# Second attention of a convolution and attention block: the weighted sums of two key steps done together

## The diff under test

The odd steps no longer issue sums. At the even steps the sums of the two steps before are issued back to back. The logits, the maxima and their order among each other stay; the sums of the last step of a block (`sums(g, KT - 1)`) stay where they were.

```diff
--- before.py
+++ after.py
@@ -1599,7 +1599,8 @@
                         for part, share in enumerate(((some + 2) // 3, (some + 1) // 3, some // 3)):
                             if part < 2:
                                 logits(g, 2 * kt + part)
-                            else:
+                            elif kt % 2 == 0:
+                                sums(g, kt - 2)
                                 sums(g, kt - 1)
                             for _ in range(share):
                                 maxima(ahead)
```

## The computation

```python
def _L1_attn_ref(x, Wq, Wk, Wv, Wo, bo):
    B, N, D = (2, 1024, 128)
    H, DH = (8, 16)
    SCALE = DH ** (-0.5)
    b, n, _ = x.shape            # here 4 images, 3136 tokens each
    q = x @ Wq
    k = x @ Wk
    v = x @ Wv
    split = lambda t: t.reshape(b, n, H, DH).transpose(0, 2, 1, 3)
    q, k, v = (split(q), split(k), split(v))
    sim = jnp.einsum('bhid,bhjd->bhij', q, k) * SCALE
    attn = jax.nn.softmax(sim, axis=-1)
    out = jnp.einsum('bhij,bhjd->bhid', attn, v)
    out = out.transpose(0, 2, 1, 3).reshape(b, n, H * DH)
    return out @ Wo + bo
```

## The kernel as it stood

| | |
|---|---|
| time, median of 3 runs | 1476.71 us (1475.29 to 1476.96) |
| profiled execution: time | 1475.77 us |
| profiled execution: span of the slowest core | 1474.0 us |
| TensorE matmul busy | 1338.0 us (91%) |
| VectorE busy | 1043.9 us (71%) |
| ScalarE busy | 931.9 us (63%) |
| logits of the maxima, matmuls (L1548) | 240.8 us |
| logits for the weights, matmuls (L1563) | 199.5 us |
| sums, matmuls (L1575) | 175.7 us |
| reductions to maxima, VectorE (L1663) | 385.6 us |
| exponentials, ScalarE (L1686) | 308.6 us |
| first and last matmul of the sums start at | 900.6 and 1340.0 us |

### Profiler output for the unedited kernel

One profiled execution on the slowest core, in us unless ns is written; L12 is line 12 of the kernel. 1 busy time (PEld: TensorE's weight loads), 2 busy tenths in 40 slices (PEclk: granted clock), 3 DMA queues, 4 the chain that ended last, 5 costly groups with the idle time before them and its releaser, 6 DMA issues. The chain is left out here.

```text
span 1474.0 us, 26520 instructions; the slowest of 8 cores (1467.3 to 1474.0 us)
## 1 busy us (share of the span) xinstructions
PE 1338.0 (91%) x10152; PEld 695.2 (47%) x10152; DVE 1043.9 (71%) x1912; ACT 931.9 (63%) x1444; POOL 215.6 (15%) x194
## 2 busy tenths in 40 slices
PE   3599639999999999999977599999999999989999
PEld 2455316666666666666645213333333333323444
DVE  5699746666766666766736597898898888833664
ACT  2499727777777777777734105666667666686552
POOL 4744322112112112112133000000000000000000
PEclk9799969999999999999989658999999999998999
DMA  9568597666766666665408850000000000000000
GB/s 234 222 196 237 174 207 170 155 161 146 172 142 160 157 156 151 154 159 143 114 10 191 202 134 1 6 1 6 2 5 7 1 18 17 1 6 28 6 6 12
DMA packets 136135, 150.12 MB, mean 102 GB/s; under 512 B 61920, under 2 KB 131496, under 8 KB 134600
## 3 DMA queue, kind: packets, MB, share of 16 engines
q1 hardware_dynamic: 135144, 147.64, 40.2%
q10 hardware_dynamic: 864, 0.77, 0.2%
HBM read 58.06 MB, written 31.31 MB: 61 GB/s over the span
## 5 line engine op out<-in xcount | busy, mean ns | idle before, releaser
L1663 DVE TENSOR_REDUCE maxima_of_parts<-max_ps 128x1 f32<-128x448 f32 x686 | 385.6, 617 | 49.1 <-PE max_ps L1548 42.2
L1686 ACT ACTIVATE weights<-s_ps 128x768 f32<-128x768 f32 (+1 forms) x400 | 308.6, 822 | 148.1 <-PE s_ps L1563 147.8
L1548 PE MATMUL max_ps<-k_stack,q_stack 96*128 96x448 bf16 (+1 forms) x728 | 240.8, 381 | 7.8 <-PEq L1176 7.4
L938 DVE CUSTOM_DVE_ANT_1 minus_logits<-logits_ps,bias_table 128x784 f32<-128x784 f32 x196 | 190.0, 970 | 33.0 <-PE logits_ps L817 32.9
L1563 PE MATMUL s_ps<-q_stack,k_stack 99*128 99x384 bf16 (+1 forms) x800 | 199.5, 335 | 6.7 <-ACT weights L1686 6.1
L1052 ACT ACTIVATE probs<-minus_logits,minus_max 128x784 f32<-128x784 f32 x196 | 185.2, 945 | 8.5 <-DVE minus_max L938 2.0
L1575 PE MATMUL sums_ps<-weights,values 128*32 128x384 f32 (+1 forms) x1600 | 175.7, 511 | 0.3 <-ACT weights L1686 0.3
L840 PE MATMUL turned_ps<-identity_w,probs 128*128 128x128 f32 x1176 | 169.1, 280 | 0.3 <-DVE probs_turned L706 0.3
L706 DVE COPY probs_turned<-turned_ps 128x512 f32<-128x512 f32 x196 | 115.6, 590 | 67.5 <-PE turned_ps L840 66.6
L840 PEld LDWEIGHTS turned_ps<-identity_w,probs 128*128 128x128 f32 x1176 | 128.8, 141 | 50.5 <-issue 43.0
L1548 PEld LDWEIGHTS max_ps<-k_stack,q_stack 96*128 96x128 bf16 (+1 forms) x728 | 66.9, 97 | 178.9 <-DVE maxima_of_parts L1663 133.4
(11 more groups left out here) (219 smaller groups left out, 1515.3 us busy)
## 6 DMA issues: line engine op xcount, KB each, us to landing
k_window_stack<-k_window_parts SPq DMA_DIRECT2D x294, 196.0 KB, 3.6
scratch_samples<-samples_sb SPq DMA_DIRECT2D x8, 2401.0 KB, 10.8
samp<-scratch_samples SPq DMA_DIRECT2D x49, 392.0 KB, 3.5
off_w_taps<-in_off_w_taps SPq DMA_DIRECT2D x14, 504.0 KB, 5.3
bias_table<-in_bias_table SPq DMA_DIRECT2D x1, 5408.0 KB, 40.2
q_window_stack<-scratch_qw_parts SPq DMA_DIRECT2D x42, 112.0 KB, 3.6
k_stack<-scratch_k_parts SPq DMA_DIRECT2D x42, 112.0 KB, 5.0
patch<-in_patches SPq DMA_DIRECT2D x4, 882.0 KB
```

Of the source, the lines that this page charges most:

```text
L938: dve.tensor_tensor_reduce(out=logit[:, g].rearrange("p (h r c) -> p h r c", h=2, c=RS), in0=wide_bank("logits", n, g)[:, :, 0:HS].rearran ...
L1548: last = pe.matmul(bank[size * place_of:size * place_of + size, 0:ROWT], qs[u][0:KD, j, first:first + size], ks[u][0:KD, j, keys], start=T ...
L1663: dve.tensor_reduce(most[:, half, i, kc:kc + 1], bank[:, 0:ROWT], AX.X, ALU.max).then_inc(max_out, 1)
L1686: act.activation(prob[:, k % RING, :, 0:width], sps[s % 2][:, :, 0:width], ACT.Exp, scale=float(HC ** -0.5)).then_inc(weights_ok, 1)
```

## Forecast, written ahead of the run

TensorE sets the pace, but doubled sums would leave VectorE dry, with three maxima banks, and ScalarE in the last block; +14, -5 and +5 us gave +14, taken as 12: 1489 us, range 1474 to 1500.

## Measured

The kernel now needs 1.8% more time.

| | before | after |
|---|---|---|
| time, median of 4 runs each | 1476.53 us (1475.29 to 1476.96) | 1503.95 us (1500.77 to 1504.84) |
| profiled execution: time | 1475.77 us | 1500.77 us |
| profiled execution: span of the slowest core | 1474.0 us | 1499.0 us |
| loop, first to last matmul of the logits `s_ps`, mean of 8 cores | 463.5 us (462.7 to 464.2) | 488.2 us (485.4 to 489.6) |

The ratio of the times is 1.0183 (95% interval 1.0166 to 1.0201): 27 us slower. The profiled executions differ by 25.0 us, and the loop alone by 24.7 us.

The account below looks back on a forecast made before the run.

Parts of the forecast that it names:

- The main cause: Behind doubled sums: 2.2 us without a maximum, banks hold 1.6 us; VectorE dry about 0.6 us per pair, before 0.36.
- The saving of a switch: Into and out of the sums: sums cost 0.93 us, streaming about 0.69, so each removed switch saves up to 0.24 us.
- Four-maxima pairs: Pairs of steps with four maxima tiles: 5.07 us instead of 4.82, about 57 pairs, +14 us.
- Three-maxima pairs: Pairs of steps with three maxima: VectorE has slack, some 26 pairs save 0.2 us each, -5 us.
- The last block: No maxima left; two logits buffers hold 1.5 us, sums and refill over 2.2: 0.4 us more per pair, twelve pairs, +5 us.
- The sum: Whole loop: +14, -5 and +5 make +14 us together, taken as 12 because parts may overlap.

Follow-up runs that it names:

- the runs with both partners made short: Kernel before and changed kernel, each with halved reductions and one head's exponentials used for both heads: 1446.46 us with sums at every step, 1434.14 us paired.

## Review

### Why the direction was right and the size too small

The prediction was 1489 us, 12 us slower, with a range up to 1500 us. Measured were 1503.95 us, 27 us slower; the direction was right, the size was less than half.

**The main cause, named and shown.** The change makes VectorE, which reduces the maxima, stand dry behind a block of sums twice as long. TensorE may run only three maxima tiles ahead, one for each free bank. In a step without sums it would be quick, but it stops when the banks are full, and VectorE sets the pace; in the doubled block of sums VectorE then empties the banks and stands dry. In a pair of steps with four maxima VectorE works 4.35 us and is dry for 0.71 us: 5.06 us, where two steps took 4.82 us. Fifty such pairs give 12.4 of the loop's 24.8 us in the core that was taken apart. With each reduction halved, and the sums paired as in the change, that pair took 4.61 us and the pairing cost nothing any more (3 us less than with single sums, by the medians); with the exponentials halved instead it stayed at 5.06 us and the kernel at 1488.67 us, 13 us over the kernel before.

**The saving of a switch: right.** The prediction took up to 0.24 us for each switch into and out of the sums. A group of sums by itself cost 0.93 us and a second one directly behind it 0.70 us, so a switch is worth 0.23 us. In the runs with both partners made short, the three-maxima pairs gained 0.24 us and the pairing 12 us in all. The Trainium skill, page "TensorEngine Tiling (Array Packing)", section "Tiling Modes", under its key properties, says that a change of the tiling mode drains TensorE; the sums use strips of 32 columns and the logits the whole array. By that rule, a removed change should give back time: the trace agrees, with 0.23 us. What these 0.23 us consist of, no run takes apart.

**Four-maxima pairs: right in size, a little high in number.** Predicted were 5.07 us instead of 4.82 us, 57 pairs, +14 us; measured 5.06 us, 50 pairs, +12.4 us. Two small errors cancel in the 5.07 us: VectorE worked 4.35 us and not 4.46 us, as eight reductions in a row take less than twice four, and was dry for 0.71 us and not 0.6 us. Why no fourth bank was there to help: the Trainium skill, page "PSUM — Partial Sum Buffer", section "PSUM: the matmul accumulator", states 8 banks of 2 KiB for each partition. The program has all eight in use, four for the logits, three for the maxima and one for the sums; no run tried another split.

**Three-maxima pairs: a step that failed.** The prediction said that "VectorE has slack, and they save 0.2 us each: -5 us". VectorE has slack, but ScalarE has not. Behind the doubled sums it is dry, and then TensorE asks for four logits pairs in a row with two buffers, so each of the two pairs in the step behind waits 0.16 us. The switch's 0.23 us is more than eaten: 4.23 us became 4.34 us. Only 16 of the 26 pairs that the prediction counted were of this kind: -3.2 us of its sum for them became +2.1 us. The prediction had applied just this limit to the last block, and left it out here. With the exponentials halved, these pairs took 3.98 us.

**The turn of the maxima: the other step that failed, and the larger.** The fourteen pairs with a transposition of maxima cost +7.7 us. The prediction has no term for them: it counted them among the others, at 0.25 us of loss or 0.2 us of gain each, which comes to nearly nothing. TensorE waits there for VectorE's chain of small instructions. At the end of a block that step took 2.87 us with sums and without: the sums used to run inside the wait, and the change moved them out, to where they cost. That is 0.64 to 0.70 us for each of seven blocks, 4.6 us in all in the four cores with the full clock there, and 5.4 us in the core that was taken apart, whose clock was lower for a part of it. With only the last pair of each block taken apart again, the wait fell from 0.90 to 0.26 us, these pairs took as long as before the change, and the loop became 5.0 us shorter in that core. The other 2.3 us are in the turns in the middle of the blocks: there TensorE waited 1.29 us where it had waited 1.07 us, and in that core the granted clock was 0.50 for 3.4 us from there, so that one pair took 8.04 us, against 6.5 us in the five cores that kept the full clock there and 5.89 us before: 1.5 of the 2.3 us are that clock, which was not in the prediction either.

**The last block: right in kind, its size by two errors.** Predicted +5 us, measured +2.8 us. The prediction took 1.78 us for every step, a pair of 3.56 us that would lose 0.4 us. But the steps alternate between 1.78 and 1.54 us; a plain pair took 3.32 us before and 3.96 us after, with ScalarE dry for 1.04 us where it was 0.26 us, so it lost 0.64 us. Only five of eleven pairs lost that much. Between them the routing work of the next stage makes steps longer anyway (4.33 us a pair on average before), and the longest pair fell from 7.06 to 5.49 us: before, it ran wholly at the granted clock of 0.50, for 10.2 us around it; after, 3.2 us of it did.

**The sum.** 14 - 5 + 5 was trimmed to 12 by 2 us for parts that may overlap. Nothing overlapped: the parts were 12.4 + 2.1 + 7.7 + 2.8 us. Between the 25.0 us by which the profiled executions differ and the 27.4 us of the medians, about 2 us stay without an explanation; the profiled execution is the fastest of the changed kernel's four, and the loop differs by 4 us among the cores of one execution, mostly by where the stretches at half clock fall.

### What to carry to other kernels

An engine that is always busy may still be the one that feeds the others, and then an even order of its work is worth more than fewer switches: before two pieces of one kind are put together, compare the longer block with what the other engines have in store (three maxima tiles lasted 1.6 us, the block and the refill took 2.2 us), for each of the partners and for each kind of step. Look also for waits that the moved work used to fill: taken out of such a wait it costs its full time somewhere else, and nothing comes back where it was. And look at the granted clock behind the waits that a change makes longer.

### What the runs showed of the hardware

- A group of fp32 sums in four strips of 32 columns, 416 wide, cost 0.93 us alone between two bf16 matmuls of the full array and 0.70 us behind another such group; for 384 columns the same difference is 0.24 us.
- A reduction of 128x448 fp32 from its bank to 128x1 took 0.615 us, and back-to-back reductions ran 0.53 us apart (eight in 4.35 us); with 224 columns it was 0.39 us. Half the columns gave 64% of the time.
- An exponential over 128x768 took 0.81 us, over 128x384 0.49 us.
- After TensorE had stood idle for 1.29 us in the changed kernel, the granted clock was 0.50 for 3.4 us in three of eight cores (thirteen matmuls of the sums in 2.64 us) and stayed 1.00 in the five others (1.45 us in one of them). After waits of 1.07 us in the same place of the kernel before it stayed 1.00 in all eight.
